# Subtracting the softmax maximum with TensorE instead of VectorE, in a fused two-attention and mixture-of-experts block

### What does this kernel compute?

```python
x = x + cross_attention(layernorm(x), ctx[:, :64])   # 16 heads of 16, causal: only the first 64 keys count
x = x + quantised_attention(layernorm(x))            # 16 heads of 16, causal, int8 inputs and ternary weights
x = x + moe(layernorm(x))                            # 8 experts of 256 -> 1024 -> 256, top 2, gelu

scores = jnp.einsum('bhqd,bhkd->bhqk', Q, K) / scale
scores = jnp.where(causal[None, None], -jnp.inf, scores)
attn = jax.nn.softmax(scores, axis=-1)               # the maximum of each row is taken off before exp
out = jnp.einsum('bhqk,bhkd->bhqd', attn, V)
```

### What does the change do?

VectorE writes the negated maximum, then a bf16 copy of it and the rest (maximum less copy) as a second bf16 part. TensorE adds both parts to the scores in PSUM: for each part and each bank a matmul of the bf16 identity with the part, broadcast over the 64 columns of a head (128 x 512), four in all. These stand in TensorE's order behind the front of the next item, ahead of the transposes of the own output and the values of the item before. ScalarE's exponentials read the PSUM banks, and the opening of the banks for the next item waits for both exponentials.

```diff
--- before.py
+++ after.py
@@ -85,6 +85,7 @@
         self.scores_half = sem("scores_half")
         self.scores_done = sem("scores_done")
         self.max_done = sem("max_done")
+        self.parts_ready = sem("parts_ready")
         self.shifted = sem("shifted")
         self.exp_done = sem("exp_done")
         self.pt_done = [sem("pt_done0"), sem("pt_done1")]
@@ -196,6 +197,7 @@
         v_bd = sb("v_bd", [P, 2, 2, PAIRS, VW])
         rmax = sb("rmax", [P, H])
         head_mask = rmax[:, 0:HG]
+        max_parts = sb("max_parts", [P, 2, H], BF16)
         probs = sb("probs", [P, H, S])
         pT = sb("pT", [P, PAIRS, P])
 
@@ -697,7 +699,7 @@
                     last.then_inc(st.scores_half, 1)
 
             def scores_first(i):
-                after(pe, st.shifted, i)
+                after(pe, st.exp_done, 2 * i)
                 for j in range(2):
                     pe.matmul(bank_s[j][:, :], ident_bf[:], causal[:].unsqueeze(1).to_broadcast([P, HG, S]),
                               start=True, stop=False, skip_group_check=True)
@@ -708,6 +710,17 @@
             def scores_second(i):
                 pe.wait_ge(st.scores_half, i + 1)
                 score_products(1)
+
+            def shift(i):
+
+                for n in range(2):
+                    pe.wait_ge(st.parts_ready, 2 * i + n + 1)
+                    for j in range(2):
+                        last = pe.matmul(bank_s[j][:, :], ident_bf[:],
+                                         max_parts[:, n, HG * j:HG * j + HG].unsqueeze(2).to_broadcast([P, HG, S]),
+                                         start=False, stop=(n == 1), skip_group_check=True)
+                        if n == 1:
+                            last.then_inc(st.shifted, 1)
 
             def probs_transposes(i, g):
                 pe.wait_ge(st.exp_done, 2 * i + g + 1)
@@ -823,6 +836,8 @@
                     if i == OWN_AT[0] - 1:
                         pe.wait_ge(wtr_copied, 2)
                     own_queries_keys(i + 1)
+                if i < LAST:
+                    shift(i)
                 if adds is not None:
                     own_out_transposes(adds)
                 if 1 <= i <= LAST:
@@ -1015,15 +1030,11 @@
             def maxima(i):
                 dve.wait_ge(st.scores_done, 2 * i + 2)
                 s = score_banks[:, :, :].rearrange("p j (h s) -> p (j h) s", s=S)
-                dve.tensor_reduce(rmax[:], s, AX.X, ALU.max).then_inc(st.max_done, 1)
-
-            def shift(i):
-                s = score_banks[:, :, :].rearrange("p j (h s) -> p (j h) s", s=S)
+                dve.tensor_reduce(rmax[:], s, AX.X, ALU.max, negate=True).then_inc(st.max_done, 1)
                 dve.wait_ge(st.max_done, i + 1)
-                for g in range(2):
-                    after(dve, st.pt_done[g], i)
-                dve.tensor_tensor(probs[:], s, rmax[:].unsqueeze(2).to_broadcast([P, H, S]),
-                                  ALU.subtract).then_inc(st.shifted, 1)
+                dve.tensor_copy(max_parts[:, 0], rmax[:]).then_inc(st.parts_ready, 1)
+                dve.wait_ge(st.parts_ready, 2 * i + 1)
+                dve.tensor_tensor(max_parts[:, 1], rmax[:], max_parts[:, 0], ALU.subtract).then_inc(st.parts_ready, 1)
 
             def normalise(i):
                 o = bank_o[:, 0:PAIRS * VW].rearrange("p (c w) -> p c w", w=VW)
@@ -1193,8 +1204,6 @@
                     maxima(i)
                 if i == OWN_AT[0] - 1:
                     ternary_columns(0, bank_k)
-                if i < LAST:
-                    shift(i)
                 if t is not None and t not in (0, T - 1):
                     moments(cross, t, 1)
                 if added is not None:
@@ -1442,10 +1451,11 @@
                     act.dma_start(w2_sb[:, e], w2[e].rearrange("(c p) d -> p c d", p=P)).then_inc(w_ready, 16)
 
             def exps(i, g):
-                act.wait_ge(st.shifted, i + 1)
+                act.wait_ge(st.shifted, 2 * i + g + 1)
+                after(act, st.pt_done[g], i)
                 u = item(i, "own")
                 p = probs[:, HG * g:HG * g + HG, :].rearrange("p h s -> p (h s)")
-                act.activation(p, p, ACT.Exp, scale=SCALE if u is None else deq[:, u % 2, 0:1]).then_inc(st.exp_done, 1)
+                act.activation(p, bank_s[g][:, :], ACT.Exp, scale=SCALE if u is None else deq[:, u % 2, 0:1]).then_inc(st.exp_done, 1)
 
             def cross_front(t, i):
                 act.wait_ge(st.tr_done, i + 1)
```

### Where does the old version spend its time?

The page is one execution under the profiler, slowest core; times in us unless marked ns, Lnnn a source line. Parts: engine busy times, 40 slices in busy tenths (PEclk is TensorE's granted clock), DMA queues, the critical chain, the costliest instruction groups (busy, mean ns, idle before and its releaser), DMA issues.

```text
span 388.1 us, 8736 instructions
## 1 busy us (share of the span) xinstructions
PE 319.4 (82%) x2859; PEld 196.6 (51%) x2860; DVE 227.8 (59%) x548; ACT 167.4 (43%) x322; POOL 171.8 (44%) x225
## 2 busy tenths in 40 slices
PE   3888799898797777429167999999999999999980
PEld 2676567677575555318123455554444555544450
DVE  3478916797788987654774455445454554544410
ACT  2345745867656775314421333434333333443330
POOL 4036434481838642220045365444555554455421
PEclk9999959999999989655569999999999999999997
DMA  8906056196191300000165254443334444444310
GB/s 251 220 19 232 3 194 219 50 321 224 33 357 49 110 2 3 0 0 0 43 200 158 76 110 111 130 112 92 90 96 102 109 114 128 108 95 95 81 25 0
DMA packets 26104, 42.32 MB, mean 109 GB/s; under 512 B 2902, under 2 KB 20188, under 8 KB 26076
## 3 DMA queue, kind: packets, MB, share of 16 engines
q0 software_dynamic: 7680, 17.92, 18.5%
q10 hardware_dynamic: 10544, 16.78, 12.7%
q1 hardware_dynamic: 7852, 7.26, 6.6%
HBM read 37.71 MB, written 4.75 MB: 109 GB/s over the span
## 4 chain that ended last, share of the span: by engine, by line
PE 64%; DVE 21%; issue 5%; ACT 4%; DMA 1%; POOL 1%; POOLq 0%; DVEq 0%; ACTq 0%
PE score_banks L936 18%; PE bank_o L959 18%; PE bank_p L599 7%; PE bank_tr L599 4%; PE bank_o L733 4%; PE score_banks L691 3%; PE bank_k L880 2%; DVE rmax L1018 2%; DVE probs L1025 2%; ACT ziT L1436 1%; DVE kb L1011 1%; PE bank_v L633 1%; PE bank_p L750 1%; PE bank_v L641 1%; PE score_banks L702 1%
## 5 line engine op out<-in xcount | busy, mean ns | idle before, releaser
L1436 ACT ACTIVATE x_sb<-w_sb 128x1024 f32 x40 | 42.2, 1058 | 116.6 <-PE bank_o L962 105.8
L936 PE MATMUL score_banks<-w_sb,wproj 128*64 x160 | 72.9, 598 | 2.0 <-DVE wproj L1379 2.0
L959 PE MATMUL bank_o<-w_sb,pT 128*64 x320 | 73.3, 382 | 0.9 <-issue 0.9
L962 PE MATMUL bank_o<-x_sb,pT 128*64 128x256 f32 x320 | 73.3, 382 | 0.0
L939 PE MATMUL score_banks<-xr,wproj 128*64 128x512 f32 x160 | 72.9, 598 | 0.0
L584 POOL DMA_INDIRECT out<-wproj,target_i x20 | 32.2, 1609 | 68.8 <-DVE wproj L1389 52.2
L1365 DVE TENSOR_TENSOR probs<-score_banks,b_rows 128x512 f32<-128x512 f32 x40 | 27.7, 691 | 49.4 <-PE score_banks L939 49.4
L959 PEld LDWEIGHTS bank_o<-w_sb,pT 128*64 128x64 f32 x320 | 42.3, 137 | 24.7 <-issue 4.7
L599 PE MATMUL bank_p<-ident,probs 128*128 128x128 f32 x288 | 43.8, 287 | 0.2 <-DVE x_sb L1171 0.2
L962 PEld LDWEIGHTS bank_o<-x_sb,pT 128*64 128x64 f32 x320 | 42.3, 137 | 0.0
L936 PEld LDWEIGHTS score_banks<-w_sb,wproj 128*64 128x64 f32 x160 | 20.3, 136 | 39.7 <-issue 39.7
(11 more groups left out here) (226 smaller groups left out, 575.6 us busy)
## 6 DMA issues: line engine op xcount, KB each, us to landing
w_sb<-in_L_ffn_w ACTq DMA_DIRECT2D x15, 1024.0 KB, 7.6
rows<-xr SPq DMA_DIRECT2D x1, 1056.0 KB, 5.4
ctx_sb<-in_ctx SPq DMA_DIRECT2D x16, 64.0 KB, 3.3
w_sb<-in_L_ffn_w SPq DMA_DIRECT2D x1, 1024.0 KB, 7.4
out<-x_sb SPq DMA_DIRECT2D x1, 1024.0 KB, 7.7
x_sb<-in_x SPq DMA_DIRECT2D x1, 640.0 KB, 5.1
wproj<-rows,source_i POOLq DMA_INDIRECT x20, 2.8
b_rows<-in_L_ffn_b,slot_e_i POOLq DMA_INDIRECT x20, 4.4
```

Of the source, the lines that this page charges most:

```text
L936: pe.matmul(bank_s[half][0:BLOCK, :], xgT[:, k, 0:BLOCK], w1_sb[:, at(e, 1), k, cols].rearrange("p e f -> p (e f)"), start=(k == 0), stop= ...
L959: pe.matmul(bank_o[0:BLOCK, 0:D], gT[:, c, 0:BLOCK], w2_sb[:, at(e, 1), c, :].rearrange("p e d -> p (e d)"), start=(c == 0), stop=(c == FC ...
L962: last = pe.matmul(bank_o[BLOCK:P, 0:D], gT[:, c, BLOCK:P], w2_lane[:, c, :], start=(c == 0), stop=(c == FC - 1))
L1436: return act.activation(dst, src, ACT.Copy)
```

### How fast was the old version?

| | |
|---|---|
| time, median of 3 runs | 386.44 us (385.83 to 391.29) |
| the profiled execution's own time | 389.89 us |
| its span | 388.1 us |
| busy over the span: TensorE, VectorE, ScalarE, GpSimd | 82%, 59%, 43%, 44% |
| from 80 to 123 us: TensorE, VectorE, ScalarE busy, granted clock | 35.77, 34.89, 28.43 of 43 us, 1.00 |
| from 123 to 160 us: the same | 26.00, 30.44, 24.22 of 37 us, 0.92 |
| from 185 us to the end (expert tiles): TensorE busy | 178.04 of 203 us |
| VectorE's subtraction (L1025), maximum (L1018), each of 16 | 1224 ns, 1220 ns (medians) |

### Faster or slower?

The kernel now needs 5.4% more time.

The changed kernel takes 409.48 us (median of 4 runs, 406.83 to 412.95) against 386.78 us (median of 4 runs); the ratio to the kernel before is 1.054 with a 95% interval of 1.0425 to 1.0655. It is slower, as forecast, but by 22.7 us instead of the forecast 10, and outside the range of 390 to 402 us.

A forecast was written before the change was run, and what follows sets the result against it. It took a chain changing between TensorE and VectorE to bound the attention steps. About 5 us from four pairs, 3.5 from the first four steps and 2.5 from the last four, less 1 for slack, gave 396.5 us, range 390 to 402.

The forecast's parts named there:

- the opening of the score banks waits for the exponentials as well: Next opening of the banks, where the next item is an own one: waiting for both exponentials adds perhaps 0.1 us.
- the price of the two small operations: VectorE, each step: two added 128x16 operations, priced by a 0.18 us neighbour, return some 0.4 of 1.22 us saved.
- the first four steps: Start of the attention, on TensorE's chain or VectorE and values in turn: 0.8 to 1 us each, about 3.5 us.
- the 1 us that it took off for unseen slack: Whole sum: 1 us subtracted from 11 us for slack that the forecaster couldn't see.
- TensorE and VectorE take turns in bounding the attention steps: Attention steps: a chain changing between TensorE and VectorE bounds them; expert tiles, over half the span, stay unchanged.
- Where the next item is an own one: Four matmuls between queries and values delay everything to the next bank opening by about 0.9 us, 1.0 with its wait.
- Where the next item is a cross one: Values begin only after the four matmuls and end behind the reciprocal's time: VectorE's saving lost, 0.2 to 0.3 us added.
- Four pairs of steps give about 5 us: Middle attention steps, own and cross next items in pairs: four pairs add about 5 us.
- The last steps give 2.5 us: Last four attention steps, at a clock partly lower: 0.3 to 1 us each, about 2.5 us.
- TensorE's waits could take the matmuls up: Rival: TensorE's waits for next inputs absorb the matmuls; 16 x 0.5 gives about 379 us; over 2% faster: chance 0.05.

### Why the direction was right and the size too small

The main cause is the length of the four added TensorE matmuls, placed so that they can begin only when VectorE's maximum is there and so that the values, queries and keys stand behind them. With the operations for the two parts left out and the matmuls kept, the kernel took 404.51 us; with each of them also cut from 512 to 64 columns, wait and place kept, 392.85 us. So this cut of the length is worth 11.7 us of the 22.7 (13.1 us if each is taken against the kernel before as it ran beside it, 386.34 and 387.75 us). The wait makes the length dear. Four such matmuls of full length, added to the kernel before at the same place but waiting for nothing, cost only 5.8 us (393.56 against 387.75). By an estimate from these times and the lengths in the traces, that is 0.36 us of their 1.03 us a step, while the cut behind the wait gave back 0.73 us a step, nearly all of the 0.75 us that it took off at full clock.

The second part is GpSimd's hold on VectorE. The small cast and the small subtraction took 1.08 to 1.76 us in five steps instead of 0.17 and ended each time with a GpSimd operation on SBUF; with the maximum written to PSUM all were 0.17 us, and the kernel took 404.86 us, 4.6 us less.

The rest, some 5 us, is the kernel that keeps the wait and the place, without the part operations and with short matmuls: 392.85 us against 387.75. As these still take 0.29 us a step, this is not the price of the wait alone. By the traces it sits at the two ends. The second step, where VectorE is late, took 13.57 us there against 9.28 before the change; the last steps took 48.25 us against 45.62, at a lower granted clock (0.50, or 1.2 GHz, from 145 us on, against 0.80 from 145 to 150 and 1.00 from 150 to 155 us), and why it fell sooner is not shown. That the opening of the score banks waits for the exponentials as well was not tried alone; TensorE's own idle time for it is 1.4 to 1.6 us over all steps in every kernel that has it, the 0.1 us a step that the prediction gave it.

Two steps of the prediction failed, the price of the two small operations and the first four steps; one more was too small, and the 1 us that it took off for unseen slack had nothing behind it. Point by point:

- *TensorE and VectorE take turns in bounding the attention steps, and the expert tiles stay as they are.* Right: behind the attention, from GpSimd's last inverse root to the end, the trace has 217.3 us before (388.1 - 170.84) and 217.4 us after (407.1 - 189.71).
- *Where the next item is an own one, the four stand between queries and values and cost about 1.0 us.* Right: such a step went from about 7.8 to 8.73 us when not held up, and queries to bank opening from 3.54 to 4.32 us.
- *Where the next item is a cross one, VectorE's saving is lost and 0.2 to 0.3 us are added.* The mechanism was right; the size was wrong, 0.7 us (9.3 to 10.0). Two terms of that sum were too small. The prediction let the first pair of matmuls run beside the making of the second part and counted 0.45 us for the second pair. On the chain all four follow the first part and take 1.04 us. And it ended the sum at the reciprocal, where 0.15 us seemed to be lost. Behind the values TensorE still has the queries and the keys, 1.09 and 0.91 us, and VectorE's key blocks wait for these: they start 5.60 us after the maximum's start instead of 4.98.
- *Two operations on 128 x 16 cost 0.4 us of VectorE's 1.22, so that VectorE saves 0.8 us a step.* Here a step failed: they were priced by a short neighbour, and what runs on GpSimd at that moment was not looked at. VectorE's busy time fell by 6.4 us, 0.4 us a step; with the maximum in PSUM it fell by 14.1 us (227.8 to 213.7), 0.9 us a step.
- *Four pairs of steps give about 5 us.* 10.9 us measured (66.15 to 77.04 us). With the maximum in PSUM 3.1 of them go; the other 7.8 us are 3.2 in the steps whose next item is a cross one, where 0.8 to 1.2 were forecast, and 4.6 in the others, where 4 were.
- *The first four steps give 0.8 to 1 us each, 3.5 us in all.* Here too a step failed: that TensorE would stand still for a late maximum was not seen. The second step alone went from 9.28 to 14.55 us. TensorE stood still for 2.16 us in it, the granted clock of 25 to 30 us was 0.68 instead of 1.00, the four matmuls and the values took 1.85 and 1.89 us instead of 1.04 and 1.13, and TensorE then waited 1.59 us instead of 0.29 for a one-off VectorE operation that had become late as well. With the values ahead of the four matmuls the step took 11.59 us. All four steps lost 5.0 us in the traces, although the one before had a stretch at half the clock from 50 to 55 us. Its fourth step took 13.92 us there; with four free matmuls added, at a clock of 1.00, that step took 11.05 us. By an estimate from these, the four steps lost about 8 us.
- *The last steps give 2.5 us.* 3.2 us measured (45.62 to 48.83), though the changed kernel had a granted clock of 1.00 up to 170 us and the kernel before 0.72 to 0.85 in parts of 140 to 160 us.
- *TensorE's waits could take the matmuls up, for about 379 us; and 1 us comes off the sum for slack.* In the place behind the maximum neither was so: the matmuls were followed by busy TensorE time on the chain, and taking two of the four away shortened a pair of steps by 0.86 us, all of their length. Where the four wait for nothing, a step whose next item is a cross one did take them up and kept its 9.3 us.

### What carries over to other kernels?

Before moving an operation to another engine, look at what its fixed order of work holds behind the new place: here 1.2 us of VectorE work that ran beside TensorE's values became 1.04 us of TensorE work ahead of them, on a chain from maximum to matmuls, values and next keys. Follow such a sum past the first consumer, to every engine that next waits for the delayed queue. And where the arithmetic allows it, shrink what is moved: a softmax may take off any value near the maximum, and one bf16 part from the reduction itself took 396.05 us where two parts took 409.48, though that is still slower than VectorE's subtraction.

### What did the hardware show that was not expected?

A VectorE operation on 16 columns can take ten times its length: the cast took 1.67 us from 74.92 to 76.59 us, while GpSimd's tensor_tensor on 768 columns ran from 74.75 to 76.55 us. The Trainium skill, page "SBUF — State Buffer", section "Who interferes with whom", says that VectorE and GpSimd share a pair of SBUF ports which one of them holds for a whole instruction, and that casts, and instructions with two SBUF inputs, can need it. The runs agree: with the input in PSUM no cast or subtraction took over 0.175 us, in all 16 steps.

TensorE's granted clock fell behind an idle time. In the second step of the changed kernel TensorE idled for 2.16 us until 26.73 us; the granted clock was 1.00 up to 26 us, 0.91 in the next microsecond, and 0.50, the lower level of 1.2 GHz, from 27 to 30 us, where the matmuls took 1.85 us instead of 1.04. With short matmuls behind the same wait TensorE idled there for 2.48 us, and the granted clock was 0.50 from 26 to 31 us. With the values ahead of the matmuls it idled for 0.69 us ahead of them, and the clock stayed at 1.00 from 25 to 32 us. That the idle time lowers the clock was not tested by itself.
